# Sorted graph attention: two VectorE operands in PSUM, and the transposed one-hot on ScalarE

**Trace summary.** One profiled execution on the slowest core, in us unless ns is written; L12 is line 12 of the kernel. 1 busy time (PEld: TensorE's weight loads), 2 busy tenths in 40 slices (PEclk: granted clock), 3 DMA queues, 4 the chain that ended last, 5 costly groups with the idle time before them and its releaser, 6 DMA issues. The chain is left out here.

```text
span 12599.8 us, 186527 instructions
## 1 busy us (share of the span) xinstructions
PE 8749.8 (69%) x47714; PEld 6990.3 (55%) x47715; DVE 6590.0 (52%) x20214; ACT 3548.6 (28%) x7308; POOL 8412.5 (67%) x8580
## 2 busy tenths in 40 slices
PE   2379988997333333457777776788787778888886
PEld 1256666666333333446666664666666546666665
DVE  7944444445222222445444446555555556777776
ACT  0000000003000000211111113666666546666665
POOL 0066677765777777677777774777777637777773
PEclk6555555556555555655555556777878777777777
DMA  1021111113111111322222223222222222222222
GB/s 44 18 63 47 48 48 48 48 47 90 52 52 52 52 52 52 110 63 65 65 66 65 65 65 100 70 71 70 70 70 70 64 55 70 70 70 70 70 71 69
DMA packets 546043, 789.00 MB, mean 63 GB/s; under 512 B 202335, under 2 KB 387167, under 8 KB 545805
## 3 DMA queue, kind: packets, MB, share of 16 engines
q0 software_dynamic: 280224, 595.14, 18.4%
q1 hardware_dynamic: 252510, 186.06, 5.3%
q10 hardware_dynamic: 13200, 6.56, 0.2%
HBM read 722.36 MB, written 71.15 MB: 63 GB/s over the span
## 5 line engine op out<-in xcount | busy, mean ns | idle before, releaser
L626 POOL DMA_INDIRECT e_rows<-table,e_idx x3328 | 3179.9, 955 | 1894.5 <-issue 1026.5
L626 POOL DMA_INDIRECT c_rows<-table,c_idx x3328 | 3268.7, 982 | 1288.8 <-issue 1049.6
L594 PE MATMUL e_ps<-e_hot,e_rows 128*128 128x64 f32 x6656 | 1782.6, 414 | 1399.6 <-DMA e_rows<-table,e_idx 1367.3
L594 PEld LDWEIGHTS e_ps<-e_hot,e_rows 128*128 128x128 f32 x6656 | 1480.2, 306 | 1719.0 <-issue 1671.7
L1288 POOL DMA_INDIRECT so_rows<-table,so_idx x1664 | 1734.9, 1043 | 520.1 <-issue 506.8
L2276 PEld LDWEIGHTS c_ps<-c_w,c_act_t 128*128 128x128 f32 x6656 | 1252.9, 290 | 842.7 <-issue 467.7
L2276 PE MATMUL c_ps<-c_w,c_act_t 128*128 128x128 f32 x6656 | 1361.2, 388 | 415.6 <-DVE c_act_t L2171 415.2
L619 DVE TENSOR_TENSOR acc<-acc,e_ps 128x64 f32 x832 | 184.4, 222 | 2417.6 <-PEq L690 2386.3
L656 ACT COPY e_idx<-src_idx 128x8 int32 x416 | 82.1, 198 | 4372.0 <-PEq L690 4300.0
L2269 PE MATMUL c_ps<-c_attr_t,c_w 50*128 50x512 f32 x1664 | 955.3, 700 | 396.3 <-ACT c_attr_t L2327 288.8
L2350 DVE TENSOR_TENSOR c_filt<-c_ps,c_b 128x512 f32<-128x512 f32 x832 | 536.1, 686 | 1003.5 <-DMA c_rows<-table,c_idx 984.9
(11 more groups left out here) (340 smaller groups left out, 12761.0 us busy)
## 6 DMA issues: line engine op xcount, KB each, us to landing
c_attr<-in_edge_attr SPq DMA_DIRECT2D x414, 200.0 KB
e_rows<-table,e_idx POOLq DMA_INDIRECT x3328
c_rows<-table,c_idx POOLq DMA_INDIRECT x3328
so_rows<-table,so_idx POOLq DMA_INDIRECT x1664
so_loc_t<-loc_rows SPq DMA_DIRECT2D x208, 128.0 KB
n_x<-x SPq DMA_DIRECT2D x75, 256.0 KB, 3.5
x<-n_out POOLq DMA_DIRECT2D x75, 256.0 KB, 3.1
table<-n_tab POOLq DMA_DIRECT2D x50, 256.0 KB, 3.1
```

The lines of the kernel that those rows point to most:

```text
L594: nc.tensor.matmul(out[:, at:at + SLOTS], left(k), hot[:, g.par, k, 0:SLOTS], start=self.apart or k % QUAD == 0, stop=self.apart or k % QU ...
L626: pool.indirect_dma_start(out=out[:, g.par, k, :], out_offset=None, in_=table[:, :], in_offset=bass.IndirectOffsetOnAxis(ap=idx[:, g.par, ...
```

**Old kernel.**

- time, median of 3 runs: 12,610.25 us (12,566.68 to 12,611.1)
- profiled execution: 12,601.64 us, span 12,599.8 us
- busy share of the whole span: PE 69%, PEld 55%, DVE 52%, ACT 28%, POOL 67%
- attention pass, window 5400 to 7200 us: PE busy 1,348.76 us, DVE 891.11, ACT 217.85, POOL 1,393.46; granted clock 0.50
- ACT, exponential of 128x32 (L1412): 229 ns
- ACT, activation of 128x512 in another layer (L2313): 687 ns
- ACT, copy of 50x512 in another layer (L2327): 1,110 ns
- DVE, `hot_t` (L1451), `msg` (L1460), `hot` (L1470) in that window: 751, 1,209 and 691 ns, once a group each

**Reference program.**

```python
h = (x @ W).reshape(N, H, C)
a_src = jnp.einsum('nhc,hc->nh', h, att_src)
a_dst = jnp.einsum('nhc,hc->nh', h, att_dst)
e = jax.nn.leaky_relu(a_src[src] + a_dst[dst], 0.2)
m = jax.ops.segment_max(e, dst, num_segments=N)
ex = jnp.exp(e - m[dst])
s = jax.ops.segment_sum(ex, dst, num_segments=N)
out = jax.ops.segment_sum(h[src] * (ex / (s[dst] + EPS))[:, :, None], dst, num_segments=N)
```

**Patch.** The first 64 lane numbers are copied once into a PSUM bank, from which VectorE's comparison that forms `hot` reads them. ScalarE writes the exponentials twice, into that PSUM bank for VectorE's message product and into SBUF as before for the matmul of the sums. `hot_t` is no longer a comparison on VectorE: ScalarE forms it as Relu(1 - |loc - row|), in two passes, and a new semaphore tells TensorE. `ps_w` moves into the bank of `ps_a` to free a bank.

```diff
@@ -1243,7 +1243,10 @@
         near_a, near_b = sb("near_a", [SLOTS, QPG, HEADS]), sb("near_b", [SLOTS, QPG, HEADS])
         e, e2, msg, by_slot = sb("e", [P, 2, G, HEADS]), sb("e2", [P, G, HEADS]), sb("msg", [P, 2, G, ROW2]), sb("by_slot", [S2, 2, ROW2])
         terms, own_t = sb("terms", [P, NPT, NEAR]), sb("own_t", [P, NPT, HEADS])
-        bk_a, bk_r, bk_q, bk_w, bk_m, bk_t, bk_s, bk_x = (bank(n) for n in ("ps_a", "ps_r", "ps_q", "ps_w", "ps_m", "ps_terms", "ps_slot", "ps_turn"))
+        bk_a, bk_r, bk_q, bk_l, bk_m, bk_t, bk_s, bk_x = (bank(n) for n in ("ps_a", "ps_r", "ps_q", "ps_lane", "ps_m", "ps_terms", "ps_slot", "ps_turn"))
+        bk_w = bk_a
+        ps_lane, ps_p = bk_l[:, 0:SLOTS], bk_l[:, SLOTS:SLOTS + GH].rearrange("p (k h) -> p k h", h=HEADS)
+        back = sb("back", [SLOTS, 1])
         ps_a, ps_r, ps_slot, ps_turn = bk_a[0:GH, 0:P], bk_r[:, 0:GH], bk_s[:, 0:ROW2], bk_x
         ps_q = bk_q[:, 0:QUAD * HEADS].rearrange("p (k h) -> p k h", h=HEADS)
         ps_m = bk_m[0:SLOTS, 0:QPG * HEADS].rearrange("p (q h) -> p q h", h=HEADS)
@@ -1253,7 +1256,7 @@
         one = {n: ctx.semaphore(f"{name}_{n}") for n in (
             "idx_staged", "a_ready", "a_turned", "scanned", "run_turned", "masked", "placed", "reduced", "tops_turned", "topped", "top_kept", "m_turned",
             "near_step", "m_ready", "terms_done", "small", "logits", "prob_ready", "msg_ready", "summed", "slots_kept", "turned", "added_acc", "added_side",
-            "terms_made", "terms_stored", "cleared", "pe_begun", "gather_begun", "dve_begun")}
+            "terms_made", "terms_stored", "cleared", "pe_begun", "gather_begun", "dve_begun", "sized", "hot_t_ready")}
         block = ctx.enter_context(nc.Block())
 
         def pipe(eng, run):
@@ -1357,6 +1360,7 @@
                         ins_.then_inc(one["placed"], 1)
                     if u:
                         pe.wait_ge(one["m_ready"], u.no + 1)
+                        pe.wait_ge(one["hot_t_ready"], u.no + 1)
                         if at is None or u.no >= 1:
                             pe.wait_ge(one["logits"], u.no)
                         for k in range(G):
@@ -1386,6 +1390,7 @@
             act.preload_act_table_set(LOG_SET)
             with chosen(act, m, f"{name}_on_act", 1):
                 at_reg = [act.alloc_register(f"{name}_kept{k}") for k in range(QPG)]
+                act.wait_ge(one["cleared"], 2)
                 act.sem_inc(one["slots_kept"], 1)
 
                 def run(f, at):
@@ -1401,6 +1406,12 @@
                             base = act.snap(at_reg[q], min_val=0, max_val=z.cols - P)
                             ins_ = nc.scalar.copy(top_c[TOPS:TOPS + HEADS, q * SLOTS:(q + 1) * SLOTS], m.side[TOPS:TOPS + HEADS, bass.ds(base, SLOTS)])
                         ins_.then_inc(one["top_kept"], 1)
+                        act.wait_ge(pair["near_in"][u.par], u.rnd * 48 + 48)
+                        if at is None or u.no >= 1:
+                            act.wait_ge(one["terms_done"], u.no)
+                        nc.scalar.activation(hot_t[:, :], loc_t[:, u.par, :], ACT.Abs, bias=back[:, 0:1]).then_inc(one["sized"], 1)
+                        act.wait_ge(one["sized"], u.no + 1)
+                        nc.scalar.activation(hot_t[:, :], hot_t[:, :], ACT.Relu, bias=1.0, scale=-1.0).then_inc(one["hot_t_ready"], 1)
                     if b:
                         act.wait_ge(one["summed"], b.no + 2)
                         act.wait_ge(one["turned"], b.no + 1)
@@ -1409,6 +1420,9 @@
                         act.wait_ge(one["logits"], u.no + 1)
                         if at is None or u.no >= 2:
                             act.wait_ge(one["summed"], u.no)
+                        if at is None or u.no >= 1:
+                            act.wait_ge(one["msg_ready"], u.no)
+                        nc.scalar.activation(ps_p, e[:, u.par, :, :], ACT.Exp)
                         nc.scalar.activation(msg[:, u.par, :, D:ROW2], e[:, u.par, :, :], ACT.Exp).then_inc(one["prob_ready"], 1)
                     if a:
                         act.wait_ge(ring["rows_in"][a.slot], a.lap * (16 * G) + 16 * G)
@@ -1428,7 +1442,9 @@
                 nc.vector.tensor_scalar(terms[:, :, SHIFTED], a_dst, m.low[:, 0:1], None, ALU.subtract).then_inc(one["terms_made"], 1)
                 nc.vector.tensor_tensor(own_t[:, :, :], a_src, a_dst, ALU.add).then_inc(one["cleared"], 1)
                 nc.vector.memset(terms[:, :, TOP], 0.0).then_inc(one["terms_made"], 1)
-                v.wait_ge(one["cleared"], 1)
+                nc.vector.tensor_copy(ps_lane, m.lane[:, 0:SLOTS])
+                nc.vector.tensor_scalar(back[:, :], m.row[0:SLOTS, 0:1], -1.0, None, ALU.mult).then_inc(one["cleared"], 1)
+                v.wait_ge(one["cleared"], 2)
                 nc.vector.scalar_tensor_tensor(terms[:, :, OWN], own_t[:, :, :], 0.2, own_t[:, :, :], ALU.mult, ALU.max).then_inc(one["terms_made"], 1)
                 nc.vector.memset(m.side[0:TOPS + HEADS, :], 0.0).then_inc(one["added_side"], 1)
                 nc.vector.memset(m.acc[:, :], 0.0).then_inc(one["added_acc"], 1)
@@ -1446,9 +1462,6 @@
                                                        ALU.is_ge, ALU.mult).then_inc(one["masked"], 1)
                     if u:
                         v.wait_ge(pair["near_in"][u.par], u.rnd * 48 + 48)
-                        if at is None or u.no >= 1:
-                            v.wait_ge(one["terms_done"], u.no)
-                        nc.vector.tensor_scalar(hot_t[:, :], loc_t[:, u.par, :], m.row[0:SLOTS, 0:1], None, ALU.is_equal)
                         v.wait_ge(one["m_turned"], u.no + 1)
                         nc.vector.tensor_tensor(near_a[:, :, :], ps_m, near[:, u.par, :, SHIFTED], ALU.add).then_inc(one["near_step"], 1)
                         v.wait_ge(one["near_step"], u.no * 2 + 1)
@@ -1458,7 +1471,7 @@
                     if c:
                         v.wait_ge(one["prob_ready"], c.no + 1)
                         nc.vector.tensor_tensor(msg[:, c.par, :, 0:D].rearrange("p k (h c) -> p k h c", h=HEADS), rows_[:, c.slot, :, 0:D].rearrange("p k (h c) -> p k h c", h=HEADS),
-                                                msg[:, c.par, :, D:ROW2].unsqueeze(3).to_broadcast([P, G, HEADS, HD]), ALU.mult).then_inc(one["msg_ready"], 1)
+                                                ps_p.unsqueeze(3).to_broadcast([P, G, HEADS, HD]), ALU.mult).then_inc(one["msg_ready"], 1)
                     if d:
                         v.wait_ge(one["placed"], d.no + 1)
                         if at is None or d.no >= 1:
@@ -1467,7 +1480,7 @@
                     if a:
                         if at is None or a.no >= R:
                             v.wait_ge(one["summed"], a.no - (R - 2))
-                        nc.vector.tensor_tensor(hot[:, a.slot, :, :], m.lane[:, 0:SLOTS].unsqueeze(1).to_broadcast([P, G, SLOTS]),
+                        nc.vector.tensor_tensor(hot[:, a.slot, :, :], ps_lane.unsqueeze(1).to_broadcast([P, G, SLOTS]),
                                                 bc(cols(m.loc, a.no * G, G), SLOTS), ALU.is_equal)
                     if u:
                         v.wait_ge(one["terms_done"], u.no + 1)
```

**Effect.** Run time went down by 1.2%.

The changed kernel took 12,451.4 us (median of 4 runs, 12,448.95 to 12,456.2) beside 12,607.02 for the kernel before: a ratio of 0.9884, 95% interval 0.9864 to 0.9905, or 155.6 us less. The predicted 12,458 us was 6.6 us off.

The account below looks back on a forecast made before the run. GpSimd's gathers were taken to bound the attention pass; a period falling from 10.84 to about 10.1 us, 0.74 less a group, saves 154 us in all, giving 12,458 us, range 12,415 to 12,550.

Parts of the forecast that it names:

- GpSimd's gathers set the attention pass: Attention pass: 1,664 gathers take 1,734.9 us and gaps 520.1, never waiting for another engine; 10.84 us for each of 208 groups.
- one of three holds taken away: VectorE's product, one-hot and transposed one-hot lengthen gathers; without these conflicts every gather takes 0.945 us, saving 0.88 a group.
- TensorE's start unmoved: TensorE still begins the terms at 4.70 us, since ScalarE's transposed one-hot ends at about 4.2, just in time.
- The next limit: VectorE–TensorE chain in the attention pass: needs about 10.07 us a group, so the period becomes about 10.1.
- the 9.96 of unhindered gathers: Attention pass: a group needs 9.96 us if every gather takes 0.945 with its gap of 0.30; 183 us less over 208 groups.
- 10.84 us a group before: Attention pass before the change: gathers and the gaps between them, divided over 208 groups.
- The strongest way to the other side: ScalarE's two passes take 2.2 us each: terms start 1.5 us later, chain about 11.6 us, time 12,770 us.
- The margin: ScalarE's transposed one-hot starts near 1.7 us and ends at about 4.2, ahead of TensorE's terms at 4.70.
- a gather of 1.29 us (0.94 undisturbed): Attention pass: the gather under way while VectorE multiplied the messages and then formed the one-hot took 1.29 us, undisturbed 0.94.

**Why the prediction was right.**

**What bounds the pass.** The prediction said that GpSimd's gathers set the attention pass, since they never waited for another engine. Right, but for the 13.3 us of idle time ahead of the first gather, which ended with ScalarE's copy of the indices and which the prediction counted as gaps between gathers: the gathers fell by 164.5 us in sum (1,734.9 to 1,570.4, mean 1,043 to 944 ns), the idle time ahead of them rose by 14.0, and the program became 155.6 us shorter (12,607.02 to 12,451.4; ratio 0.9884, 0.9864 to 0.9905).

**The main cause.** VectorE instructions that read two operands from SBUF hold back the gathers that start in them, and the change puts one operand of each large one into PSUM. Before, 204 gathers began in the message product and took 110.2 us too long in sum, and another 40.6 us fell on gathers that began in or just ahead of the transposed one-hot's comparison, which the change takes off VectorE; after, gathers still began in the product, and none was held. The cause was shown by itself: one extra product of 1.21 us a group, put into VectorE's idle time of the changed kernel, lengthened the mean gather from 944 to 991 ns and the pass by 64.6 us with both operands in SBUF; the same product with one operand in PSUM left the gathers at 944 ns and the pass within 0.3 us. All 205 gathers that began inside the first were held, none of the 186 inside the second. The program's time does not show this as clearly: two of the four executions with both operands in SBUF took 12,456 and 12,458 us, as quick as with one in PSUM; they were not profiled, and why is open. Undoing the PSUM operand of the message product alone lengthened the gathers by 46.3 us in sum (program 12,487.53 us), of the one-hot comparison alone by 38.1 us (12,476.43).

The Trainium skill ("SBUF — State Buffer", Who interferes with whom) states that a VectorE instruction with two SBUF inputs contends with a GpSimd instruction that reads SBUF, and one with a single SBUF input outside the fast modes does not; the two extra products agree, 991 against 944 ns. The same page of the Trainium skill (SBUF: two separate sides) has whichever of the two starts first keep the shared ports for its whole length. The trace shows less for the gather: with the product reading SBUF, a gather that began 0.12 us ahead of a product took 0.94 us and left the product at 1.21 us, so neither held the other.

**Moving the transposed one-hot off VectorE.** The prediction counted it as one of three holds taken away, with TensorE's start unmoved. That is right beside the PSUM operands, as the gathers show: with the comparison back on VectorE the gathers were 32.0 us longer and the program took 12,461.73 us, a ratio to before of 0.9894 (0.9877 to 0.991), which the times cannot tell from the whole change. By itself the move is a loss: with both VectorE operands in SBUF as before it gave 12,672.51 us, a ratio of 1.0034 (1.002 to 1.0048), and gathers of 1,783.1 us. So the gain is not VectorE's relief. The 40.6 us of the transposed one-hot went, but the one-hot comparison, which before held a single gather by 0.4 us (beside a long one at the start of the pass), now cost 77.1 us in sum, since with VectorE's steps moved gathers began inside it.

**The next limit.** The prediction took the period down to about 10.1 us, held there by the chain of VectorE and TensorE (10.07), not to the 9.96 of unhindered gathers. Measured: 2,089.0 us of gathering over 208 groups, 10.04 us each, and in one stretch 10.08 from one VectorE scan to the next without a wait ahead of the scan; gathers now wait at times for the message product to free a ring slot (12.8 us in 1,800, 13.7 over the pass). Inside the pass 12.8 of the 164.5 us off the gathers came back as idle time, which leaves, to rounding, the 151.8 by which the pass became shorter.

That the total came within 6.6 us is partly luck. The prediction's 10.84 us a group before was measured as 10.77 from first gather to last, mostly since it included the 13.3 us ahead of the first gather, and its 10.1 after as 10.04; the two errors cancel in the difference, 0.74 predicted and 0.73 measured. Its own sum, 12,610.25 less 154, gives 12,456 and not 12,458.

**ScalarE in time.** The strongest way to the other side was that ScalarE's two passes take 2.2 us each and delay TensorE by 1.5 us a group. They took 1.15 and 1.06 us (estimated 1.2), and TensorE waited 0.8 us for them in 1,800. The margin was wider than predicted, 2 us and not half of one, mostly because ScalarE began earlier; the likely reason is that it no longer waits for late rows (11.6 us of waiting in 1,800, before 307.9), which no run tested by itself.

**What the prediction did not see.** About 13.5 of the 164.5 us are a single gather of 14.46 us at the start of the pass, no repeated hold; that it would go too was luck. The prediction put a gather of 1.29 us (0.94 undisturbed) down to the product and the one-hot comparison behind it. It came from the product alone: the gather began 0.47 us before the product's end and was 0.35 us late, and the comparison added nothing. And the three parts do not add up: put back one at a time, the transposed one-hot, the product and the one-hot comparison lengthen the gathers by 32.0, 46.3 and 38.1 us, 116 in sum, where in the kernel before the gathers that began in them were 40.6, 110.2 and 13.9 us late (the last with the long gather). What an instruction costs depends on where it stands against the gathers.

**What to carry to other kernels.**

Where GpSimd's gathers bound a stage, look for the ones that are longer than the shortest and for the VectorE instruction that each started in; moving one of its two SBUF operands to PSUM costs VectorE nothing here (1,209 and 1,205 ns) and frees the gather; the price was a second exponential of 0.20 us a group on ScalarE, which had time to spare. Judge such a cost by gathers that start inside the instruction, not by the instruction's length: taking 0.75 us of other work off VectorE made the same holds cost more, and one part of a good change, taken alone, was a loss.

**What the runs showed of the hardware that was not expected.**

A hold can begin long before the VectorE instruction is seen to run. In the kernel before, one gather began at 5400.44 us and took 14.46 us (POOL, then DVE, same stretch of its timeline):

```profile
5400.44 14.46 POOL L1288 DMA_INDIRECT so_rows<-table,so_idx  x1 [0.30 <-issue]
...
5402.72 10.83 DVE L1434 MEMSET acc<- 128x12928 f32 x1 [2.64 <-issue]
5413.48 0.62 DVE L1470 TENSOR_TENSOR so_hot<-lane,loc 128x512 f32<-128x512 f32 x1
```

It ended at 5414.90, that is 0.80 us after the end of the first one-hot comparison (5414.10), which stood behind the memset in VectorE's order. The memset is not what held it: in the changed kernel, where the comparison behind it reads one operand from PSUM, the same 10.83 us of memset passed with every gather at 0.94 or 0.95 us. The long gather came back (13.73 and 13.72 us) in both kernels whose first comparison read two SBUF operands again, and in none of the five whose comparison read PSUM. When exactly the hold begins was not measured; that it is taken while the comparison still waits behind the memset is the reading that fits all of these.

The fast comparison that forms the transposed one-hot shows something like it. In the changed kernel with that comparison back on VectorE, 85 gathers that began 0.1 to 0.45 us before its recorded start were held, 14.1 us in sum, while VectorE still waited for or ran the short instruction ahead of it (POOL, then DVE):

```profile
5482.02 1.32 POOL L1291 DMA_INDIRECT so_rows<-table,so_idx  x1 [0.30 <-issue]
...
5482.36 0.19 DVE L1454 SCALAR_TENSOR_TENSOR so_run_e<-last,so_ps_r 128x32 f32<-128x32 f32 x1 [0.56 <-PE so_ps_r L1334]
5482.47 0.75 DVE L1460 TENSOR_SCALAR so_hot_t<-so_loc_t,row 64x1024 f32<-64x1024 bf16 x1
```

The gather began 0.45 us before the comparison and was free again, by its extra time, about 0.07 us before it. Why such a hold ends there, and the long one only near the end of its comparison, is open.
